# Attention of a two-layer kernel: the order of Pool's and VectorE's work, and who makes the outgoing rows

## The chip, the cores and the metric

The kernel runs on one core of a Trainium2 chip (trn2). Its time is the device time of one execution in microseconds; of several runs the median is given. The profile shows one execution. PE is TensorE, DVE is VectorE, ACT is ScalarE, POOL is GpSimd and SP is SyncE, whose queue issues the transfers.

## What is computed

Two Flamingo layers on 2 x 1024 rows of 256 numbers. Each layer is an attention over 77 context rows with 16 heads of 16 numbers, then a mixture of experts; both are added to the rows behind a tanh gate.

```
x = x + tanh(g_xattn[0]) * L0_xattn(layernorm(x), ctx, ...)   # with output projection Wo, bo
x = x + tanh(g_ffn[0])   * L0_ffn(layernorm(x), ...)          # shared expert + 15 experts, top 3, + layernorm(x)
x = x + tanh(g_xattn[1]) * L1_xattn(layernorm(x), ctx, ...)   # no output projection
x = x + tanh(g_ffn[1])   * L1_ffn(layernorm(x), ...)          # 8 experts, top 2
```

```
q, k, v  = heads of layernorm(x) Wq + bq, ctx Wk + bk, ctx Wv + bv
attn     = softmax(q k^T / 4, over the 77 keys)
out      = attn v
layernorm(x) = (x - mean) / sqrt(var + 1e-5)
```

## The kernel before

The 2048 rows are 16 tiles of 128 rows and stay in SBUF as `x`, float32. Each layer runs four stages one behind the other: attention, routing, experts, combination. The change lies in the attention alone.

The attention is a software pipeline written out by hand. Every engine has its own program, which runs over the same steps n = -3, -2, ... and does in step n its share for several tiles at once. The engines are tied by semaphores alone; each executes its instructions strictly in the written order. In step n:

- Pool makes the **incoming rows** `xn` of tile n + 3: (x - mean) * rstd, the layer norm in front of the attention (L510). The mean and rstd of all 16 tiles are there before the stage starts. `xn` has two buffers.
- PE makes the scores of tile n + 1 (L534), transposes the probabilities of tile n in three rounds (L548), makes the queries of tile n + 2 (L565), transposes the incoming rows of tile n + 3 (L579) and the outgoing rows of an earlier tile (L584), and makes the router's logits (L600) and the product of probabilities and values of tile n (L607). Layer 0 also has the transposes of the attention's output (L555) and its projection (L589).
- ACT exponentiates tile n (L618), copies what PE transposed out of PSUM (L623 to L643) and makes the float16 high half of a piece of expert weights (`weights`, from the float32 `stage`; L647).
- DVE takes the reciprocals and normalises the heads of tile n - 1 (L676, L680), adds the result to `x` (L658), takes the row statistics of the new `x` (L663 to L672), the maxima of the scores of tile n + 1 (L699), subtracts them (the shift, L703), makes the **outgoing rows** `rows_n` (the layer norm behind the attention, which the router and the experts read; L688), the float16 rest of their transposes, the low columns (L694), and the low half of the piece of weights (L710).

`UPD` is how many steps a tile lies behind when its `x` is updated: 2 in layer 0, where the projection stands between, and 1 in layer 1. `OUT` = UPD + 1 is the distance of the outgoing rows, `LOG` = UPD + 2 that of the logits. Between the update and the outgoing rows the rstd is needed: DVE writes the variance (L672, semaphore `mean_done`) and Pool raises it to the power -1/2 (L505, `rstd_done`). L505 stands first in Pool's step, ahead of L510.

In layer 0 (`out_proj`, `shared`) Pool also adds the projection's bias to `x` (L514) and adds the gated outgoing rows to `x` in two operations (L520, L522). In layer 1 Pool has only L505 and L510.

SP loads one piece of weights in step n into `stage[n % 2]`, once DVE has made the low half of piece n - 2 (`w_low`, L489), and behind it stores the outgoing rows of tile n - OUT (L494). L697 to L710 and the loop from L713 are DVE's; L501 to L522 are Pool's.

Of the kernel before, what the change touches and what calls it, by code (L numbers as in the profile page):

```python
# [28 lines left out]
ALU = mybir.AluOpType  # L29
# [7 lines left out]
NT = B * S // P  # L37
# [69 lines left out]
class Build:  # L107
# [323 lines left out]
    def attention(self, L):  # L431

        nc, cfg, ins = self.nc, LAYERS[L], self.ins
        out_proj, E = cfg["out_proj"], cfg["experts"]
# [4 lines left out]
        with ExitStack() as tmp:  # L439
            sb = lambda name, shape, dt: tmp.enter_context(nc.sbuf_tensor(pre + name, shape, dt))  # L440
            psb = lambda name, shape: tmp.enter_context(nc.psum_tensor(pre + name, shape, F32))
            rows_n = sb("rows_n", [P, 2, D], F32)
# [24 lines left out]
            xn_ready, tx_turned, xn_t_ready, q_done, q_t_ready = (sem(x) for x in ("xn_ready", "tx_turned", "xn_t_ready", "q_done", "q_t_ready"))  # L467
# [31 lines left out]
            @block.gpsimd  # L499
            def _(pool):  # L500
                for n in steps:  # L501
                    if inside(n - UPD):
                        c = n - UPD
                        pool.wait_ge(mean_done, c + 1)
                        nc.gpsimd.tensor_tensor(self.rstd[:, c:c + 1], self.rstd[:, c:c + 1], self.half[:, 0:1], ALU.pow).then_inc(rstd_done, 1)  # L505
                    if inside(n + 3):
                        a = n + 3
                        if a >= 2:
                            pool.wait_ge(tx_turned, a - 1)
                        nc.gpsimd.tensor_scalar(xn[:, a % 2, :], self.x[:, a, :], self.mean[:, a:a + 1], self.rstd[:, a:a + 1],  # L510
                                                ALU.subtract, ALU.mult).then_inc(xn_ready, 1)
                        if out_proj:
                            pool.wait_ge(xn_ready, a + 1)
                            nc.gpsimd.tensor_tensor(self.x[:, a, :], self.x[:, a, :], self.bo_row[:], ALU.add).then_inc(bo_added, 1)  # L514
                    if cfg["shared"] and inside(n - OUT):
                        c = n - OUT
                        pool.wait_ge(rows_ready, c + 1)
                        if c >= 1:
                            pool.wait_ge(base_step, 2 * c)
                        nc.gpsimd.tensor_scalar(based[:], rows_n[:, c % 2, :], self.tg[:, 2 * L + 1:2 * L + 2], None, ALU.mult).then_inc(base_step, 1)  # L520
                        pool.wait_ge(base_step, 2 * c + 1)
                        nc.gpsimd.tensor_tensor(self.x[:, c, :], self.x[:, c, :], based[:], ALU.add).then_inc(base_step, 1)  # L522
# [126 lines left out]
            @block.vector  # L649
            def _(dve):  # L650
                def residual(c):
                    if out_proj:
                        dve.wait_ge(proj_done, c + 1)
                        dve.wait_ge(bo_added, c + 1)
                    else:
                        dve.wait_ge(att_done, c + 1)
                    branch = ps_o if out_proj else att[:].rearrange("p h d -> p (h d)")
                    nc.vector.scalar_tensor_tensor(out=self.x[:, c, :], in0=branch, scalar=self.tg[:, 2 * L:2 * L + 1],  # L658
                                                   in1=self.x[:, c, :], op0=ALU.mult, op1=ALU.add).then_inc(x_updated, 1)

                def sums(c):
                    dve.wait_ge(x_updated, c + 1)
                    nc.vector.bn_stats(stats[:, c % 2, :], self.x[:, c, :]).then_inc(sums_done, 1)  # L663

                def spread(c):
                    dve.wait_ge(sums_done, c + 1)
                    nc.vector.bn_aggr(mv1[:, c % 2, :], stats[:, c % 2, :]).then_inc(spread_done, 1)

                def keep_mean(c):
                    dve.wait_ge(spread_done, c + 1)  # L670
                    nc.vector.tensor_copy(self.mean[:, c:c + 1], mv1[:, c % 2, 0:1])
                    nc.vector.tensor_scalar(self.rstd[:, c:c + 1], mv1[:, c % 2, 1:2], EPS, None, ALU.add).then_inc(mean_done, 1)  # L672

                def reciprocals(c):
                    dve.wait_ge(av_done, c + 1)
                    nc.vector.reciprocal(rec[:], ps_av[:, :, HD:HD + 1]).then_inc(rec_done, 1)  # L676

                def heads(c):
                    dve.wait_ge(rec_done, c + 1)
                    nc.vector.tensor_tensor(att[:], ps_av[:, :, 0:HD], rec[:].broadcast_to([P, HEADS, HD]), ALU.mult).then_inc(att_done, 1)  # L680

                def rows_out(c):
                    dve.wait_ge(rstd_done, c + 1)
                    if c >= 2:
                        dve.wait_ge(self.rows_stored[c % 2], 16 * (c // 2))
                        if cfg["shared"]:
                            dve.wait_ge(base_step, 2 * (c - 1))
                    nc.vector.tensor_scalar(rows_n[:, c % 2, :], self.x[:, c, :], self.mean[:, c:c + 1], self.rstd[:, c:c + 1],  # L688
                                            ALU.subtract, ALU.mult).then_inc(rows_ready, 1)

                def columns_low(c):
                    dve.wait_ge(rows_high, c + 1)
                    at = slice(c * P, (c + 1) * P)
                    nc.vector.tensor_tensor(self.xt[:, 1, :, at], ps_tx[:, D:2 * D].rearrange("p (c t) -> p c t", c=DC),  # L694
                                            self.xt[:, 0, :, at], ALU.subtract).then_inc(rows_low, 1)

                def maxima(a):  # L697
                    dve.wait_ge(scores_done, a + 1)
                    nc.vector.tensor_reduce(smax[:, a % 2], scores, AX_X, ALU.max).then_inc(smax_done, 1)  # L699

                def shift(a):
                    dve.wait_ge(smax_done, a + 1)
                    nc.vector.tensor_tensor(probs[:, a % 2].rearrange("p (q h) k -> p q h k", q=NQ), scores,  # L703
                                            smax[:, a % 2].unsqueeze(3).broadcast_to([P, NQ, HQ, KEYS]), ALU.subtract).then_inc(shifted, 1)

                def weight_low(n):
                    e, m = n // 2, n % 2
                    dve.wait_ge(w_high, n + 1)
                    high, low = (self.weights[:, e, w, m * WPART:(m + 1) * WPART] for w in (0, 1))
                    nc.vector.scalar_tensor_tensor(out=low, in0=stage[:, m, :], scalar=WSCALE, in1=high,  # L710
                                                   op0=ALU.mult, op1=ALU.subtract).then_inc(w_low, 1)

                for n in steps:  # L713
                    if out_proj:
                        if inside(n - 2):
                            residual(n - 2)
                        if inside(n - 1):
                            reciprocals(n - 1)
                        if inside(n - 2):
                            sums(n - 2)  # L720
                        if inside(n - 1):
                            heads(n - 1)
                        if inside(n - 2):
                            spread(n - 2)
                            keep_mean(n - 2)
                    elif inside(n - 1):
                        reciprocals(n - 1)
                        heads(n - 1)
                        residual(n - 1)
                        sums(n - 1)  # L730
                    if inside(n + 1):
                        maxima(n + 1)
                    if not out_proj and inside(n - 1):
                        spread(n - 1)
                        keep_mean(n - 1)
                    if inside(n + 1):
                        shift(n + 1)
                    if inside(n - OUT):
                        rows_out(n - OUT)
                        columns_low(n - OUT)  # L740
                    if inside(n):
                        weight_low(n)
                dve.wait_ge(logits_done, NT)
                nc.vector.scalar_tensor_tensor(out=self.logits[:, :, 0:E], in0=ps_l, scalar=1.0 / WSCALE,
                                               in1=self.bg_row[:, 0:E].unsqueeze(1).broadcast_to([P, NT, E]), op0=ALU.mult, op1=ALU.add).then_inc(logits_out, 1)
                dve.wait_ge(logits_out, 1)
# [786 lines left out]
```

## Time and profile before

| what | us |
|---|---|
| median of 3 runs | 925.74 (922.28 to 929.65) |
| the profiled execution | 922.94 |
| its span, first to last instruction | 921.2 |
| attention of layer 0 | about 34 to 180 |
| attention of layer 1 | about 559 to 728 |

The page gives for the whole span: PE busy 767.8 us (83%), DVE 579.7 (63%), ACT 408.1 (44%), POOL 356.1 (39%). The mean granted clock of TensorE is 0.917 of full speed. These shares are means over stages with different limits, so the rows further down are those of single stages and steps. In a row of the timeline the first number is the start in microseconds from the beginning of the span, the second the time it was busy; the brackets at the end give the idle time of the engine before it and whose work ended it.

### The profile page before, as it was taken

Reading aid. Unit: us, or ns where it says so; the run is one execution under the profiler, and the core shown is the slowest. Engines: PE = TensorE matmul, PEld = TensorE weight load, DVE = VectorE, ACT = ScalarE, POOL = GpSimd, SP = SyncE. Lnnn points to the kernel's source line nnn. Section 1 sums busy time; section 2 is a strip of 40 time slices with the busy share of each in tenths; the row PEclk is TensorE's granted clock in tenths of the full one; section 3 lists DMA queues with packets and bytes.
Section 4 is the critical chain, followed back from the end, with each engine's and each line's share of the span. In section 5 each row is a group of like instructions: output and inputs, shape, how many; then the busy total and the mean of one; then the engine's idle time right before and its main releaser. Section 6 shows DMA issues by size and latency. Waiting matters only on the chain. (4 is left out here: it accounts for less than half of the span.)

```text
span 921.2 us, 17197 instructions
## 1 busy us (share of the span) xinstructions
PE 767.8 (83%) x5328; PEld 589.8 (64%) x5328; DVE 579.7 (63%) x1207; ACT 408.1 (44%) x832; POOL 356.1 (39%) x403
## 2 busy tenths in 40 slices
PE   4599998699994999999996795878887429999956
PEld 3487777566662777777774684667766316777735
DVE  2677778699733666666663453666666666666633
ACT  2165665376661444444443232545444114444414
POOL 2524553445442555655562003121111044555520
PEclk9999999899997999999998777997888659999988
DMA  5112222242315554555552721112112301222218
GB/s 154 49 47 86 86 69 77 62 151 92 116 47 177 154 161 162 161 161 160 157 163 90 219 68 46 52 59 85 59 58 85 156 29 59 82 81 81 82 40 274
DMA packets 53344, 96.59 MB, mean 105 GB/s; under 512 B 9382, under 2 KB 32298, under 8 KB 53132
## 3 DMA queue, kind: packets, MB, share of 16 engines
q1 hardware_dynamic: 43564, 69.00, 24.1%
q0 software_dynamic: 9696, 26.49, 8.5%
q8 instruction: 50, 0.82, 0.4%
q14 instruction: 34, 0.28, 0.1%
HBM read 75.88 MB, written 19.58 MB: 104 GB/s over the span
## 5 line engine op out<-in xcount | busy, mean ns | idle before, releaser
L1042 POOL DMA_INDIRECT expert_rows_out<-l_e_y,dest_of_slot x101 | 99.7, 987 | 125.9 <-DVE l_e_y L1170 125.9
L1086 PE MATMUL l_e_ps_y<-weights,l_e_hh 128*128 x808 | 137.9, 273 | 0.4 <-DVE l_e_hl L1161 0.4
L1068 PE MATMUL l_e_ps_h<-weights,l_e_xh 128*128 x404 | 122.7, 386 | 2.2 <-DVE l_e_h_pre L1153 2.0
L1123 ACT CAST l_e_hh<-l_e_ps_t 128x512 f16<-128x512 f32 x101 | 59.2, 586 | 137.6 <-PE l_e_ps_t L1077 137.6
L1037 POOL DMA_INDIRECT l_e_xin<-rows_normalised,row_of_slot x101 | 98.2, 973 | 47.2 <-issue 35.3
L1086 PE MATMUL l_e_ps_y<-weights,l_e_hl 128*128 x404 | 110.1, 273 | 0.0
L505 POOL TENSOR_TENSOR rstd<-rstd,neg_half 128x1 f32<-128x1 f32 x32 | 18.5, 578 | 196.6 <-DVE rstd L672 196.6
L607 PE MATMUL l_ps_ta<-l_vals,weights 128*128 128x102 f32 (+1 forms) x640 | 93.8, 312 | 0.0
L1161 DVE TENSOR_TENSOR l_e_hl<-l_e_ps_t,l_e_hh 128x512 f16<-128x512 f32 x101 | 69.9, 692 | 32.7 <-ACT l_e_hh L1123 32.7
L607 PEld LDWEIGHTS l_ps_ta<-l_vals,weights 128*128 128x128 f32 (+1 forms) x640 | 89.8, 226 | 0.2
L1086 PEld LDWEIGHTS l_e_ps_y<-weights,l_e_hh 128*128 128x128 f16 x808 | 79.1, 98 | 9.0 <-issue 0.9
L1068 PE MATMUL l_e_ps_h<-weights,l_e_xl 128*128 x202 | 77.7, 385 | 0.0
L1111 ACT CAST l_e_xh<-l_e_ps_x 128x256 f16<-128x256 f32 x101 | 37.6, 372 | 71.1 <-PE l_e_ps_x L1059 71.1
L1117 ACT ACTIVATE l_e_h<-l_e_h_pre 128x512 f32<-128x512 f32 x101 | 63.9, 633 | 5.1 <-DVE l_e_h_pre L1153 5.1
L1077 PEld LDWEIGHTS l_e_ps_t<-ident,l_e_h 128*128 128x128 f32 x404 | 50.4, 141 | 19.8 <-ACT l_e_h L1117 0.9
L1153 DVE SCALAR_TENSOR_TENSOR l_e_h_pre<-l_e_ps_h,l_e_b 128x512 f32<-128x512 f32 x62 | 42.9, 692 | 31.3 <-PE l_e_ps_h L1068 31.3
L1433 POOL TENSOR_TENSOR d_hl<-d_h,d_hh 128x512 f16<-128x512 f32 x32 | 44.0, 1376 | 47.9 <-ACT d_hh L1410 47.9
L699 DVE TENSOR_REDUCE l_smax<-l_ps_s 128x16 f32<-128x1232 f32 x32 | 45.9, 1435 | 25.4 <-PE l_ps_s L534 25.0
L1258 PE MATMUL l_c_ps_mix<-weights,l_c_diag 128*128 128x256 f32 x160 | 42.6, 435 | 22.4 <-DMA weights<-expert_rows_out 22.4
L1143 DVE TENSOR_TENSOR l_e_xl<-l_e_ps_x,l_e_xh 128x256 f16<-128x256 f32 x101 | 42.9, 425 | 28.8 <-ACT l_e_xh L1111 22.1
L1077 PE MATMUL l_e_ps_t<-ident,l_e_h 128*128 128x128 f32 x404 | 60.6, 273 | 0.4 <-DVE l_e_hl L1161 0.4
L1068 PEld LDWEIGHTS l_e_ps_h<-weights,l_e_xh 128*128 128x128 f16 x404 | 39.8, 98 | 30.4 <-issue 5.6
(204 smaller groups left out, 1540.3 us busy)
## 6 DMA issues: line engine op xcount, KB each, us to landing
weights<-in_weights SPq DMA_DIRECT2D x32, 512.0 KB, 4.1
l_e_b<-in_biases SPq DMA_DIRECT2D x62, 256.0 KB, 3.4
d_stage<-in_weights SPq DMA_DIRECT2D x18, 512.0 KB, 4.4
weights<-expert_rows_out SPq DMA_DIRECT2D x16, 384.0 KB, 5.4
rows_normalised<-l_rows_n SPq DMA_DIRECT2D x32, 128.0 KB, 1.7
weights<-expert_rows_out SPq DMA_DIRECT2D x16, 256.0 KB, 3.9
weights<-in_biases SPq DMA_DIRECT2D x1, 3072.0 KB, 11.0
x_all<-in_x SPq DMA_DIRECT2D x4, 512.0 KB, 7.1
```

The source lines that it names most:

```text
L607: mm = nc.tensor.matmul(ps_av[:, w0:w0 + VW, :].rearrange("p h e -> p (h e)"), probs_t[0:chunk_rows(c), c, :], vals[0:chunk_rows(c), n // ...
L699: nc.vector.tensor_reduce(smax[:, a % 2], scores, AX_X, ALU.max).then_inc(smax_done, 1)
L1037: nc.gpsimd.indirect_dma_start(xin[:, a % XB, :], None, self.xd, bass.IndirectOffsetOnAxis(ap=self.row_of_slot[:, a:a + 1], axis=0)).then_ ...
L1042: nc.gpsimd.indirect_dma_start(self.yg, bass.IndirectOffsetOnAxis(ap=self.dest_of_slot[:, c:c + 1], axis=0), y[:, c % 2, :], None).then_in ...
L1068: mm = nc.tensor.matmul(ps_h[:], part[:, t % 2, c, :], weight(t, w, c * HID, HID), start=(c == 0 and part is xh and w == 0), stop=(c == DC ...
L1077: mm = nc.tensor.transpose(ps_t[:, c * P:(c + 1) * P], h[:, t % 2, c * P:(c + 1) * P], self.ident[:])
L1086: mm = nc.tensor.matmul(ps_y[:, t % 2, 0:D], part[:, t % 2, c, :], weight(t, w, DC * HID + c * D, D), start=(c == 0 and part is hh and w = ...
L1117: nc.scalar.activation(h[:, t % 2, :], h_pre[:], ACT.Gelu).then_inc(h_ready, 1)
L1123: nc.scalar.copy(hh[:, t % 2].rearrange("p c t -> p (c t)"), ps_t[:]).then_inc(hh_ready, 1)
L1143: nc.vector.tensor_tensor(xl[:, t % 2].rearrange("p c t -> p (c t)"), ps_x[:, t % 2, 0:D], xh[:, t % 2].rearrange("p c t -> p (c t)"), ALU ...
L1161: nc.vector.tensor_tensor(hl[:, t % 2].rearrange("p c t -> p (c t)"), ps_t[:], hh[:, t % 2].rearrange("p c t -> p (c t)"), ALU.subtract).t ...
L1433: self.nc.gpsimd.tensor_tensor(self.hl[:, i % self.HB, :], self.h[:, i % 2, :], self.hh[:, i % self.HB, :], ALU.subtract).then_inc(self.hl ...
```

## The change

Three things, in the attention only. Layer 0 is the case `out_proj`, layer 1 the other.

1. Pool makes the incoming rows before the power, in both layers.
2. The outgoing rows come earlier in a step. In layer 0 DVE makes them ahead of the maxima, not behind the shift. In layer 1 Pool makes them, between the incoming rows and the power, and DVE no longer does.
3. DVE makes the low half of a piece of weights one step later, ahead of the low columns and not behind them.

```diff
             def _(pool):
                 for n in steps:
-                    if inside(n - UPD):
-                        c = n - UPD
-                        pool.wait_ge(mean_done, c + 1)
-                        nc.gpsimd.tensor_tensor(self.rstd[:, c:c + 1], self.rstd[:, c:c + 1], self.half[:, 0:1], ALU.pow).then_inc(rstd_done, 1)
                     if inside(n + 3):
...
+                    if not out_proj and inside(n - OUT):
+                        c = n - OUT
+                        pool.wait_ge(rstd_done, c + 1)
+                        if c >= 2:
+                            pool.wait_ge(self.rows_stored[c % 2], 16 * (c // 2))
+                            pool.wait_ge(tx_turned, n + 2)
+                        nc.gpsimd.tensor_scalar(rows_n[:, c % 2, :], self.x[:, c, :], self.mean[:, c:c + 1], self.rstd[:, c:c + 1],
+                                                ALU.subtract, ALU.mult).then_inc(rows_ready, 1)
+                    if inside(n - UPD):
+                        c = n - UPD
+                        pool.wait_ge(mean_done, c + 1)
+                        nc.gpsimd.tensor_tensor(self.rstd[:, c:c + 1], self.rstd[:, c:c + 1], self.half[:, 0:1], ALU.pow).then_inc(rstd_done, 1)
...
-                for n in steps:
+                for n in range(-3, NT + LOG):
                     if out_proj:
...
                             spread(n - 2)
                             keep_mean(n - 2)
+                        if inside(n - OUT):
+                            rows_out(n - OUT)
                     elif inside(n - 1):
...
                     if inside(n + 1):
                         shift(n + 1)
+                    if inside(n - 1):
+                        weight_low(n - 1)
                     if inside(n - OUT):
-                        rows_out(n - OUT)
                         columns_low(n - OUT)
-                    if inside(n):
-                        weight_low(n)
```

DVE in a steady step of layer 1, before. The row l_att is the heads' normalisation, `weights<-l_ps_s` the shift, `weights<-weights` the low half, `xt_all` the low columns.

```order
L676 RECIPROCAL l_rec<-l_ps_ta 128x16
L680 TENSOR_TENSOR l_att<-l_ps_ta,l_rec 128x256
L658 SCALAR_TENSOR_TENSOR x_all<-l_att,tanh_gates,x_all 128x256
L663 BN_STATS l_stats<-x_all 128x6
L699 TENSOR_REDUCE l_smax<-l_ps_s 128x16
L667 BN_AGGR l_mv<-l_stats 128x2
L671 COPY mean<-l_mv 128x1
L672 TENSOR_SCALAR rstd<-l_mv 128x1
L703 TENSOR_TENSOR weights<-l_ps_s,l_smax 128x1232
L688 TENSOR_SCALAR l_rows_n<-x_all,mean,rstd 128x256
L694 TENSOR_TENSOR xt_all<-l_ps_tx,xt_all 128x2x128
L710 SCALAR_TENSOR_TENSOR weights<-weights 128x1024
```

The same step after the change, where the lines of DVE have numbers that are 8 higher:

```order
L684 RECIPROCAL l_rec<-l_ps_ta 128x16
L688 TENSOR_TENSOR l_att<-l_ps_ta,l_rec 128x256
L666 SCALAR_TENSOR_TENSOR x_all<-l_att,tanh_gates,x_all 128x256
L671 BN_STATS l_stats<-x_all 128x6
L707 TENSOR_REDUCE l_smax<-l_ps_s 128x16
L675 BN_AGGR l_mv<-l_stats 128x2
L679 COPY mean<-l_mv 128x1
L680 TENSOR_SCALAR rstd<-l_mv 128x1
L711 TENSOR_TENSOR weights<-l_ps_s,l_smax 128x1232
L718 SCALAR_TENSOR_TENSOR weights<-weights 128x1024
L702 TENSOR_TENSOR xt_all<-l_ps_tx,xt_all 128x2x128
```

L688's outgoing rows have gone from the step, and the low half now stands between the shift and the low columns.

Pool at the start of layer 1, before:

```order
L510 TENSOR_SCALAR l_xn<-x_all,mean,rstd 128x256 x4
L505 TENSOR_TENSOR rstd<-rstd,neg_half 128x1
L510 TENSOR_SCALAR l_xn<-x_all,mean,rstd 128x256
L505 TENSOR_TENSOR rstd<-rstd,neg_half 128x1
L510 TENSOR_SCALAR l_xn<-x_all,mean,rstd 128x256
```

and after the change:

```order
L506 TENSOR_SCALAR l_xn<-x_all,mean,rstd 128x256 x5
L522 TENSOR_TENSOR rstd<-rstd,neg_half 128x1
L506 TENSOR_SCALAR l_xn<-x_all,mean,rstd 128x256
L517 TENSOR_SCALAR l_rows_n<-x_all,mean,rstd 128x256
L522 TENSOR_TENSOR rstd<-rstd,neg_half 128x1
L506 TENSOR_SCALAR l_xn<-x_all,mean,rstd 128x256
L517 TENSOR_SCALAR l_rows_n<-x_all,mean,rstd 128x256
```

One more tile of incoming rows stands ahead of the first power, and each step has an outgoing tile between incoming rows and power.

## Rows read from the trace of the kernel before

**Rows 1.** windows: us; PE, PEld, DVE, ACT, POOL busy; PEclk; DMA share, GB/s

```profile
65.00:157.00 92.00, 84.67 (x680) 71.65 (x681) 71.01 (x136) 54.88 (x120) 43.96 (x53) 1.00 0.25 79
587.80:705.00 117.20, 94.17 (x666) 80.68 (x664) 78.24 (x144) 56.49 (x119) 20.71 (x23) 0.87 0.21 66
```

**Rows 2.** waits of PE, 560 to 728: us in total, times, longest

```profile
PE l_ps_tx L579 <- POOL l_xn L510: 30.7, 13, 8.2
```

**Rows 3.** timeline of layer 0: PE's outgoing transposes, ACT's copy for the projection

```profile
102.85 0.44 PE L584 MATMUL l_ps_tx<-ident,l_rows_n 128*128 128x128 f32 x2 [0.64 <-DVE l_rows_n L688]
...
152.94 0.41 PE L584 MATMUL l_ps_tx<-ident,l_rows_n 128*128 128x128 f32 x2 [0.95 <-DVE l_rows_n L688]
...
159.80 0.39 ACT L630 COPY l_att_t<-l_ps_o 128x256 f32<-128x256 f32 x1
...
161.33 0.41 PE L584 MATMUL l_ps_tx<-ident,l_rows_n 128*128 128x128 f32 x2 [1.97 <-DVE l_rows_n L688]
```

**Rows 4.** timeline of PE, layer 1: step without and with a wait

```profile
574.12 1.13 PE L565 MATMUL l_ps_tq<-l_xn_t,l_wq 128*128 128x128 f32 x8
...
575.09 0.38 PE L579 MATMUL l_ps_tx<-ident,l_xn 128*128 128x128 f32 x2
...
602.29 0.41 PE L579 MATMUL l_ps_tx<-ident,l_xn 128*128 128x128 f32 x2 [2.32 <-POOL l_xn L510]
...
602.91 2.46 PE L607 MATMUL l_ps_ta<-l_vals,weights 128*128 128x102 f32 x20
...
605.30 1.31 PE L534 MATMUL l_ps_s<-l_keys_bd,l_q_t 64*128 64x308 f32 x8
...
607.96 1.13 PE L565 MATMUL l_ps_tq<-l_xn_t,l_wq 128*128 128x128 f32 x8
```

**Rows 5.** timeline of Pool, layer 1

```profile
581.76 0.56 POOL L505 TENSOR_TENSOR rstd<-rstd,neg_half 128x1 f32<-128x1 f32 x1 [16.23 <-DVE rstd L672]
...
609.19 0.56 POOL L505 TENSOR_TENSOR rstd<-rstd,neg_half 128x1 f32<-128x1 f32 x1 [7.04 <-DVE rstd L672]
...
609.74 1.28 POOL L510 TENSOR_SCALAR l_xn<-x_all,mean,rstd 128x256 f32<-128x256 f32 x1
...
700.51 0.56 POOL L505 TENSOR_TENSOR rstd<-rstd,neg_half 128x1 f32<-128x1 f32 x1 [8.35 <-DVE rstd L672]
```

**Rows 6.** timeline of DVE, layer 1, one step

```profile
603.63 0.42 DVE L694 TENSOR_TENSOR xt_all<-l_ps_tx,xt_all 128x256 f16<-128x256 f32 x1 [1.74 <-ACT xt_all L643]
...
604.59 1.23 DVE L710 SCALAR_TENSOR_TENSOR weights<-weights 128x1024 f16<-128x1024 f32 x1 [0.53 <-ACT weights L647]
...
605.73 0.25 DVE L676 RECIPROCAL l_rec<-l_ps_ta 128x16 f32<-128x16 f32 x1
...
609.02 1.43 DVE L703 TENSOR_TENSOR weights<-l_ps_s,l_smax 128x1232 f32<-128x1232 f32 x1
...
610.37 0.41 DVE L688 TENSOR_SCALAR l_rows_n<-x_all,mean,rstd 128x256 f32<-128x256 f32 x1
```

**Rows 7.** timeline of Pool and DVE in the routing of layer 0

```profile
212.89 3.79 POOL L1433 TENSOR_TENSOR d_hl<-d_h,d_hh 128x512 f16<-128x512 f32 x2 [2.04 <-ACT d_hh L1410]
...
215.59 1.88 DVE L958 TENSOR_TENSOR weights<-weights,l_pair_no 128x744 bf16<-128x744 bf16 x1
...
226.76 0.92 DVE L958 TENSOR_TENSOR weights<-weights,l_pair_no 128x744 bf16<-128x744 bf16 x1
```

**Rows 8.** timeline of PE, the last steps of layer 1

```profile
702.25 0.41 PE L584 MATMUL l_ps_tx<-ident,l_rows_n 128*128 128x128 f32 x2 [1.51 <-DVE l_rows_n L688]
...
710.38 0.66 PE L584 MATMUL l_ps_tx<-ident,l_rows_n 128*128 128x128 f32 x2 [2.79 <-DVE l_rows_n L688]
...
711.04 4.57 PE L607 MATMUL l_ps_ta<-l_vals,weights 128*128 128x102 f32 x20
```

**Rows 9.** issues of transfers, 560 to 730: KB each, median us to landing

```profile
weights<-in_weights SPq DMA_DIRECT2D x15, 512.0 KB, 4.1
```

**Rows 10.** timeline of ACT, layer 1: the high half

```profile
603.49 1.07 ACT L647 ACTIVATE weights<-weights 128x1024 f16<-128x1024 f32 x1
```

## The prediction

> **What bounds the two attention stages now.** I began with the busy time by stage. In the steady part of layer 0 TensorE is busy 84.67 of 92.00 us at a granted clock of 1.00; in that of layer 1 it is busy 94.17 of 117.20 us at 0.87 [rows 1]. The first stretch is 11 tile steps (8.4 us each), the second 12 (9.8 us each), although layer 1 has less to do: no output projection. So TensorE is nearly the bound of layer 0, and something else sets the pace of layer 1. Everything outside these stages is untouched by the diff, and I leave it at its time.
>
> The waits name it. In layer 1 the transposes of the incoming rows (L579) waited 30.7 us in 13 pieces for Pool's L510 [rows 2]; the longest, 8.2, is the start-up. In one steady step: the queries' matmuls (L565) start at 607.96, and L579 should follow 0.97 us later, as it does where nothing is waited for (574.12 to 575.09) [rows 4]. But Pool stands in its power (L505) until DVE has the tile's variance, at 609.19, then makes the incoming rows in 1.28 us, to 611.02 [rows 5]. The incoming rows need none of that: their tile lies four ahead, with mean and spread from long before. TensorE loses (30.7 - 8.2) / 12 = 1.9 us in each step, and the granted clock of 0.87 says that part of what follows runs at 1.2 GHz. Over 12 periods, from 581.76 to 700.51 [rows 5], a step costs 9.90 us.
>
> In layer 0 the wait is another: L584 waits for DVE's outgoing rows, 0.64 us in each of ten steps (102.85 is one), 0.95 in the next and 1.97 in the one after [rows 3]. DVE makes these rows only behind the maxima and the shift, though their spread was ready a step before.
>
> **Layer 0, the sum.** DVE now makes outgoing rows ahead of the maxima. They are there 2.9 us earlier (the shift's 1.43 us, [rows 6], and maxima over as many elements), so L584 follows L579 at once: 10 x 0.64 = 6.4, plus 0.95. In the step of 161.33 the projection behind L584 needs ScalarE's copy, which ends at 159.80 + 0.39 = 160.19 [rows 3], so I take 1.2 of the 1.97. Sum 8.5 us. Against it: the maxima begin up to 0.4 us later. DVE has 6.5 us of work per step (71.01 / 11, [rows 1]) and the step left is 92.00 / 11 - 0.64 = 7.7, so that is covered by 1 us of slack. The low weight half no longer waits for ScalarE's high half of the same step; it costs the same time elsewhere. Pool's new order takes nothing out: the next incoming rows only come earlier, and the power is wanted a step later. Cost of both: nothing, hidden under TensorE; without that cover the 0.4 us per step would eat most of the gain.
>
> **Layer 1, the steady steps.** Three things change. (a) Pool makes the incoming rows first: they are ready some 5 us before L579 wants them. (b) Pool makes the outgoing rows, one more operation of 1.28 us in place of DVE's 0.41 [rows 5, 6]. They are made at the start of a step from the spread of the step before. After the variance Pool has 0.56 + 1.28 + 1.28 = 3.1 us to do, from 609.19 to about 612.3, and TensorE wants both at the L579 of the next step, over 5 us behind that. Nothing waits. (c) The low half (L710) goes behind the shift.
>
> TensorE's step without waits, at the full clock: from L534 to L565 607.96 - 605.30 = 2.66; to L579 0.97; from L579 to the next L534 605.30 - 602.29 = 3.01. Together 6.64 us [rows 4]. DVE's, start to start: 610.37 - 605.73 = 4.64 from the reciprocals to the end of the shift; L710 604.59 to 605.73 = 1.14; L694 0.42 [rows 6]. Together 6.2, without L688. So DVE would be hidden by only 0.4 us.
>
> Two things can use this up. One is Pool beside DVE. DVE's shift ends at 610.37, where L710 would now start; Pool's L510 runs to 611.02. Would L710 wait for it? Elsewhere a DVE operation with two SBUF inputs does: L958 takes 0.92 us alone and 1.88 beside two Pool tensor_tensors that end at 216.68 [rows 7]. Yet beside Pool's L510 DVE's L688 took 0.41, its usual time [rows 6]. If L710 waits, that is 0.65 us per step, and 0.15 for the residual beside the outgoing rows: 6.2 + 0.8 = 7.0. If not, 6.64. L510 is the same kind of operation as here, so I stay nearer to the low end: **6.75 us per step**. The Trainium skill (GPSIMD Engine Reference, Key points) says that GpSimd shares its SBUF interfaces with VectorE, with contention where VectorE's instruction runs in a 2-port mode or has two SBUF inputs. By that rule the low half would collide in every step, and the sum would be 3 us worse; L958 agrees with it, L688 does not.
>
> The other is the load of the next half weight. It now starts one step later: the buffer is free only when L710 has read it, about 0.3 us before the next step begins, and landing takes 4.1 us [rows 9]. ScalarE wants the piece some 5 us into the step (its L647 stands at 603.49, 1.2 us behind L579, [rows 4, 10]). Margin about 1 us. I cost it at nothing; a landing of 6 us would cost about 0.5 us per step.
>
> And the clock: layer 0, with gaps of 0.64 us per step, kept 1.00 [rows 1]; the new layer 1 has shorter ones. I take the full clock. Gain: 118.75 - 12 x 6.75 = 37.8 us.
>
> **Layer 1, the last steps.** Behind 700.51 the waits on outgoing rows are 1.51 and 2.79 us, and the multiplication by the values behind the second took 4.57 us at the low clock [rows 8] where it takes 2.46 at the full one [rows 4]. I count 1.5 + 2.3 (of the 2.79 I leave 0.5 to ScalarE's copies of the probabilities, which stand before the same transposes) + 2.1 = 5.9. The last two tiles end in a chain of DVE, Pool, TensorE and ScalarE: outgoing rows cost 0.9 us more on Pool, but the one of the last tile is no longer queued behind the low columns of the tile before. I count zero, between -1 and +1.
>
> **The sum**: 8.5 + 37.8 + 5.9 = 52 us. The profiled execution took 922.94 us (span 921.2), so it would take 871; the median of three runs was 925.74, 2.8 above it, which would give 873.5. I forecast 872, and for this case 867 to 878.
>
> **Rivals.**
> 1. *DVE or the weight load becomes the bound of layer 1*, at about 7.5 us per step: DVE loses 0.8 us to Pool and 0.5 more to late weights. 12 x 0.75 = 9 us less gain: 881. For it: only 0.4 us of slack on DVE, 1 us on the load. Against: the 0.41 of L688. Chance 0.13.
> 2. *The clock still falls*. Of the 9.90 us per step, 6.64 are work and (30.7 - 8.2) / 12 = 1.87 the wait [rows 2]; the other 1.39 is what the low clock costs. If the short gaps that remain are enough for that, it stays: 12 x 1.3 = 16 us less gain, 888. Against: layer 0 at 1.00. Chance 0.07.
> 3. *The wait moves instead of going*: L584 waits for Pool's outgoing rows, because these stand behind the incoming ones and behind the wait for the store of two tiles before, and waits as long as L579 did: 6.64 + 1.87 = 8.5 us per step, 12 x 1.75 = 21 us less, 893. The store is 128 KB and is issued a step and a half earlier, which speaks against it. Chance 0.04.
> 4. *Slower than before*: DVE and Pool exclude each other in all they do. Then a step of layer 0 is 6.5 + 4.0 (43.96 / 11 of Pool, [rows 1]) = 10.5 instead of 8.4, 12 x 2.1 = 25 us more; one of layer 1 is 6.2 + 3.1 = 9.3 plus 1.39 of low clock, 10.7 instead of 9.90, 10 us more; 5.9 come back at the end: 923 + 25 + 10 - 6 = 952. It decides from where DVE waits for about seven tenths of Pool's time. DVE's shift at 609.02 kept its 1.43 us with Pool's power and incoming rows beside it [rows 5, 6], so this has 0.03.
> 5. *The change does little* (within 1%, about 9 us, which is what a measurement of this kernel can tell from no change): only layer 0 gains. 0.02.
>
> The forecast keeps 0.71. The range of 8 in 10 takes in the first case whole, rival 1 and the nearer part of 2, and some 4 us below the case's own low end if Pool's relief starts earlier than I count: **863 to 884**. Faster by over 1%: 0.95; within: 0.02; slower: 0.03.
>
> **What the new profile would show.** Right: a period of 6.6 to 7.0 us between Pool's powers in layer 1, granted clock near 1.00 there, no wait of L579 for Pool, and no wait of L584 in the steady steps of either layer; layer 0 at 7.7 us per step. DVE's low half at 1.23 us means no collision; at 1.6 to 1.9 us, the 7.0. ScalarE's high half waiting for a DMA would show the late load. Wrong: a new releaser in front of L579, L584 or L548 with over 0.7 us per step, or a clock under 0.95 in the steady part of layer 1; then the gain of layer 1 is mis-sized, not that of layer 0.

## The result, and the profile after

The changed kernel took 862.31 us (median of 4 runs, 858.71 to 864.10) beside 926.84 of the kernel before (4 runs): ratio 0.9303, 95% interval 0.9251 to 0.9355. It is faster, as forecast, but by 64.5 us, not 54, and the median lies 0.7 us below the range.

The page of the changed kernel, part 1 (busy us, share of the span, instructions):

```profile
PE 746.0 (87%) x5328; PEld 571.4 (66%) x5328; DVE 569.0 (66%) x1191; ACT 405.5 (47%) x832; POOL 388.2 (45%) x419
```

The windows of the changed kernel (us; PE, PEld, DVE, ACT, POOL busy; PEclk; DMA share, GB/s): the steady part of layer 0, that of layer 1, and layer 1's last steps.

```profile
65.00:146.00 81.00, 81.00 (x669) 70.83 (x670) 67.56 (x132) 53.40 (x120) 46.30 (x51) 1.00 0.28 88
577.10:649.60 72.50, 71.27 (x613) 61.51 (x612) 66.65 (x122) 50.90 (x110) 36.66 (x33) 1.00 0.33 101
649.60:671.00 21.40, 14.54 (x136) 12.20 (x135) 16.32 (x34) 10.48 (x20) 8.95 (x8) 0.88 0.31 93
```

In both steady parts PE is now busy nearly all the time (81.00 of 81.00 and 71.27 of 72.50 us), at the full granted clock (2.4 GHz). In [rows 1] it was busy 84.67 of 92.00 us, and 94.17 of 117.20 at 0.87.

To see where the time went I cut both profiled executions at Pool's first incoming rows and at its first instruction of the routing:

| stretch, us | before | after | gain | forecast |
|---|---|---|---|---|
| start, to layer 0's attention | 34.71 | 34.39 | 0.3 | 0 |
| attention of layer 0 | 146.21 | 135.09 | 11.1 | 8.5 |
| between (unchanged code) | 378.35 | 379.62 | -1.3 | 0 |
| attention of layer 1 | 169.33 | 122.26 | 47.1 | 43.7 |
| rest (unchanged code) | 192.6 | 190.9 | 1.7 | 0 |

The whole gain lies in the two attentions. PE's waits, 545 to 671 in the changed kernel (us in total, times, longest), the first four:

```profile
PE l_ps_tx L587 <- POOL l_xn L506: 8.2, 1, 8.2
PE l_ps_tx L592 <- POOL l_rows_n L517: 4.4, 2, 4.0
PE l_ps_s L542 <- DVE weights L711: 1.8, 1, 1.8
PE l_ps_tx L592 <- ACT weights L635: 1.0, 2, 0.5
```

L587 is the old L579 [rows 2] and L592 the old L584. (Line numbers belong to a kernel: in some of the kernels below these two keep the old numbers, in those where Pool's program has grown they have the new ones.) Its 8.2 at the start stayed; the 12 waits of the steps are gone, and none took their place before the last tiles. One step of layer 1 in the changed kernel, PE (start, us busy):

```profile
617.22 2.46 PE L615 MATMUL l_ps_ta<-l_vals,weights 128*128 128x102 f32 x20
619.60 1.31 PE L542 MATMUL l_ps_s<-l_keys_bd,l_q_t 64*128 64x308 f32 x8
...
622.26 1.13 PE L573 MATMUL l_ps_tq<-l_xn_t,l_wq 128*128 128x128 f32 x8
623.23 0.38 PE L587 MATMUL l_ps_tx<-ident,l_xn 128*128 128x128 f32 x2
623.45 0.38 PE L592 MATMUL l_ps_tx<-ident,l_rows_n 128*128 128x128 f32 x2
```

From L542 to L573 2.66 us, to L587 0.97, as in [rows 4]. The step is 6.60 us.

DVE and Pool beside each other, the same kernel:

```profile
609.79 1.43 DVE L711 TENSOR_TENSOR weights<-l_ps_s,l_smax 128x1232 f32<-128x1232 f32 x1
609.96 0.56 POOL L522 TENSOR_TENSOR rstd<-rstd,neg_half 128x1 f32<-128x1 f32 x1 [3.12 <-DVE rstd L680]
610.51 1.22 POOL L506 TENSOR_SCALAR l_xn<-x_all,mean,rstd 128x256 f32<-128x256 f32 x1
611.14 1.22 DVE L718 SCALAR_TENSOR_TENSOR weights<-weights 128x1024 f16<-128x1024 f32 x1
611.72 1.73 POOL L517 TENSOR_SCALAR l_rows_n<-x_all,mean,rstd 128x256 f32<-128x256 f32 x1
...
613.10 0.26 DVE L684 RECIPROCAL l_rec<-l_ps_ta 128x16 f32<-128x16 f32 x1 [0.41 <-PE l_ps_ta L615]
```

DVE's low half (L718) starts 0.63 us into Pool's incoming rows and takes its usual 1.22. Pool's outgoing rows (L517), begun under it, take 1.73 where they take 1.22 elsewhere. Pool still idles 3.12 us per step, so that costs nothing. DVE idles 0.41.

### The profile page after: what moved, and what is told of

It is laid out like the page before. It is cut to its first block and busy times, and to the rows that moved or that the text cites. A ratio compares the mean times of both kernels' runs of the same rounds, so it can differ in the third digit from the quotient of the medians.

```text
span 862.3 us, 17197 instructions
## 1 busy us (share of the span) xinstructions
PE 746.0 (87%) x5328; PEld 571.4 (66%) x5328; DVE 569.0 (66%) x1191; ACT 405.5 (47%) x832; POOL 388.2 (45%) x419
## 5 line engine op out<-in xcount | busy, mean ns | idle before, releaser
L615 PE MATMUL l_ps_ta<-l_vals,weights 128*128 128x102 f32 (+1 forms) x640 | 78.0, 278 | 0.0
L615 PEld LDWEIGHTS l_ps_ta<-l_vals,weights 128*128 128x128 f32 (+1 forms) x640 | 74.2, 192 | 0.2
L522 POOL TENSOR_TENSOR rstd<-rstd,neg_half 128x1 f32<-128x1 f32 x32 | 21.3, 667 | 113.9 <-DVE rstd L680 106.4
```

What stands on the lines that cost most here:

```text
L615: mm = nc.tensor.matmul(ps_av[:, w0:w0 + VW, :].rearrange("p h e -> p (h e)"), probs_t[0:chunk_rows(c), c, :], vals[0:chunk_rows(c), n // ...
```

## The experiments

Each stretch below is that of the table. "Steady" are the 12 periods of layer 1 between Pool's first and thirteenth power there (before 118.75 us, after 78.58). A clean period is one whose matmuls all ran at the full clock. The experiments ran in three groups, and the kernel before took 924.22, 920.04 and 918.93 us in them (926.84 beside the changed kernel). So a difference of under 1% between groups is settled neither by medians nor by ratios, and the stretches of the profiled executions decide.

### Pool's order alone (before + one move)

```diff
                 for n in steps:
-                    if inside(n - UPD):
-                        ...
                     if inside(n + 3):
...
+                    if inside(n - UPD):
+                        ...                    # the power, now behind the incoming rows
```

> The kernel before with the new order on Pool alone (incoming rows ahead of the power, both layers). Theory A, two waits side by side in layer 1: Pool's incoming rows (ready 611.02) and DVE's outgoing rows (ready 610.78) come at almost the same time, and the wait of L579 hides that of L584. Taking the first away leaves the second: about 0.5 us per step of layer 1 gained, the clock still falls, 5 to 8 us in all, ratio about 0.993; layer 0 the same. Theory B, the wait for the incoming rows was the whole cost of layer 1: 12 x (1.87 + 1.39) = 39 us gained, ratio 0.957.

904.08 us, ratio 0.9767 (0.9705 to 0.9829): 20.1 us less, where I had expected 5 to 8. Layer 0 did not move (146.39, steps of 8.33); layer 1's attention gave 14.8 us. Its steady part took 103.03 us, 15.7 less. PE's waits in this kernel, 555 to 728:

```profile
PE l_ps_tx L584 <- DVE l_rows_n L688: 22.4, 16, 2.7
PE l_ps_tx L579 <- POOL l_xn L506: 8.2, 1, 8.2
```

The wait for incoming rows is gone, but L584, the next transposes, now waits for DVE's outgoing rows. The clean period fell from 8.88 to 8.34 as expected; the rest of the gain I had not expected. It is clock: 7 of 12 periods took the clean 8.34 or 8.35, where before 3 had taken 8.87 or 8.88, and the granted clock over the 12 is 0.90.

### Early outgoing rows alone (before, DVE makes them ahead of the maxima, both layers)

```diff
+                    if inside(n - OUT):
+                        rows_out(n - OUT)
                     if inside(n + 1):
                         maxima(n + 1)
...
                     if inside(n - OUT):
-                        rows_out(n - OUT)
                         columns_low(n - OUT)
```

> The kernel before with the outgoing rows ahead of the maxima on DVE, in both layers. Layer 0: the whole gain of the change there, a step of 7.47 us instead of 8.33, 11 us. Layer 1: L579 still waits for Pool, and the variance comes 0.35 us later than before, so theory A says 0.3 to 0.4 us more per step, 4 to 5 us lost; together 6 us gained, ratio 0.993. If layer 0 gained by Pool's order or by the later low half, it stays at 8.33 here.

904.38 us, ratio 0.9781 (0.9746 to 0.9815), 19.8 us less where I had expected 6. Layer 0: 135.12 us and steps of 7.47, the change's whole gain there. Layer 1's steady part became *longer*, 124.02 us: three periods of 10.0 to 10.5, then clean ones of 9.15 in turn with ones of about 11.35, at the low clock in part. From its timeline:

```profile
615.72 0.56 POOL L505 TENSOR_TENSOR rstd<-rstd,neg_half 128x1 f32<-128x1 f32 x1 [7.36 <-DVE rstd L672]
616.27 1.22 POOL L510 TENSOR_SCALAR l_xn<-x_all,mean,rstd 128x256 f32<-128x256 f32 x1
617.64 0.41 PE L579 MATMUL l_ps_tx<-ident,l_xn 128*128 128x128 f32 x2 [2.34 <-POOL l_xn L510]
617.88 0.38 PE L584 MATMUL l_ps_tx<-ident,l_rows_n 128*128 128x128 f32 x2
```

L579 holds PE here, and the outgoing rows ahead of the maxima put DVE's variance, on which Pool's power waits, later. Layer 1 gained 6.3 us behind the steady part instead, and 2.0 ahead of it, where kernels with the same start differ by as much. The profiled execution has 11.1 and 3.0 us less in the two attentions; what is left of the 19.8 is no work of the attentions.

### Both moves, nothing else (rows stay on DVE, low half stays where it was)

The two diffs above together.

> The kernel before with two moves only: Pool's power behind the incoming rows, and DVE's outgoing rows ahead of the maxima in both layers; outgoing rows stay on DVE, the low half stays at the end of the step. Theory (the two moves carry the whole gain, each is worth little without the other in layer 1, because the wait moves to the other of L579 and L584): 858 to 863 us, steps of 6.6 us in layer 1, L1 attention 120 us. Alone the moves gained 16.1 and 16.9 us against their kernel before, 2.2 and 2.1 us per step at most; together they should gain about 60. Rival (the parts add up, and the rest came from the relief of DVE): 885 to 892 us, steps of 7.5 us and more.

(The 16.1 and 16.9 in that text are set against other runs; against their own runs of the kernel before the single moves gained 20.1 and 19.8 us.)

862.96 us, ratio 0.9388 (0.9345 to 0.9431), 56.0 us less. Its window of the steady part:

```profile
573.60:645.80 72.20, 70.97 (x614) 61.17 (x614) 69.87 (x133) 50.66 (x110) 18.35 (x21) 1.00 0.32 101
```

Steps of 6.60 and 6.61 from the fifth on, 78.72 us in all. **The two moves carry the gain.** Alone they moved the steady part by -15.7 and +5.3 us, together by -40.0. The ratio is 0.9388 beside the change's 0.9303, but the medians (862.96 and 862.31) agree, and so do the attentions: 134.94 and 120.73 us here, 135.09 and 122.26 with the change. The two ratios differ because their kernels before do (918.93 and 926.84).

The reason is that a step of layer 1 had two loops through the same heads. The first is L607, DVE's heads and statistics, the power, the incoming rows, L579, and back to L607. In the kernel before, L607 starts at 602.91 and DVE's reciprocals at 605.73, the power at 609.19, the incoming rows end at 611.02 [rows 4, 5, 6], and then

```profile
611.17 0.65 PE L579 MATMUL l_ps_tx<-ident,l_xn 128*128 128x128 f32 x2 [2.08 <-POOL l_xn L510]
```

L607 follows L579 by 0.62 us (602.29 to 602.91): 8.88 us from L607 to L607. The second loop is L607, DVE's statistics, maxima, shift and outgoing rows, L584, L607. It shows in the kernel with Pool's order alone:

```profile
611.17 2.46 PE L607 MATMUL l_ps_ta<-l_vals,weights 128*128 128x102 f32 x20
613.99 0.25 DVE L676 RECIPROCAL l_rec<-l_ps_ta 128x16 f32<-128x16 f32 x1
618.63 0.40 DVE L688 TENSOR_SCALAR l_rows_n<-x_all,mean,rstd 128x256 f32<-128x256 f32 x1
619.09 0.44 PE L584 MATMUL l_ps_tx<-ident,l_rows_n 128*128 128x128 f32 x2 [1.52 <-DVE l_rows_n L688]
619.52 2.46 PE L607 MATMUL l_ps_ta<-l_vals,weights 128*128 128x102 f32 x20
```

8.35 us from L607 to L607. PE's own work is 6.60. The longer loop sets the pace, and each move cuts one. DVE, busy 69.87 of 72.20 us, had just room for it.

### Outgoing rows on Pool behind the power (before + one part of the change)

```diff
+                    if not out_proj and inside(n - OUT):   # Pool, behind its incoming rows; the power stays first
+                        ...
+                        nc.gpsimd.tensor_scalar(rows_n[:, c % 2, :], ...)
...
-                        rows_out(n - OUT)
+                        if out_proj:
+                            rows_out(n - OUT)
```

> The kernel before with the outgoing rows of layer 1 on Pool, behind the incoming rows; the power stays first. Theory A: the wait for the incoming rows stays as it was, 0 to 3 us gained (ratio 0.997 to 1.0), layer 0 the same. Theory C, DVE's 0.4 us and its chain carry part of layer 1: 12 x 0.4 = 5 us gained.

941.12 us, ratio 1.0131 (1.0069 to 1.0193): 1.3% slower, where I had expected 0 to 3 us gained or at most 5. The steady part took 131.44 us, 10.95 per step.

```profile
617.36 1.22 POOL L510 TENSOR_SCALAR l_xn<-x_all,mean,rstd 128x256 f32<-128x256 f32 x1
618.57 1.22 POOL L521 TENSOR_SCALAR l_rows_n<-x_all,mean,rstd 128x256 f32<-128x256 f32 x1
618.73 0.41 PE L587 MATMUL l_ps_tx<-ident,l_xn 128*128 128x128 f32 x2 [0.89 <-POOL l_xn L510]
619.84 0.44 PE L592 MATMUL l_ps_tx<-ident,l_rows_n 128*128 128x128 f32 x2 [0.70 <-POOL l_rows_n L521]
```

Both transposes wait, one behind the other, for two operations that wait for the power.

### The whole change, but the power first

```diff
+                    if inside(n - UPD):
+                        ...                    # the power, back ahead of the incoming rows
                     if inside(n + 3):
```

> The change with Pool's old order, the power ahead of the incoming rows. Layer 0 keeps 7.47 us (the incoming rows are ready 0.4 us before L587 wants them), and layer 1 goes back to the pattern of the kernel before with outgoing rows on Pool: 9.7 us per step at the full clock and 11 to 12 at the low one, 50 us slower than the change, about 914. If the gain of layer 1 came from relieving DVE instead, it stays near 862.

936.6 us, ratio 1.018 (1.0105 to 1.0256). Layer 0 kept its gain (135.76, steps of 7.47); the steady part of layer 1 took 140.53 us. PE's waits, 545 to 728, and a window of the steady part:

```profile
PE l_ps_tx L592 <- POOL l_rows_n L521: 20.5, 14, 3.4
PE l_ps_tx L587 <- POOL l_xn L510: 16.0, 12, 1.7
```

```profile
590.00:700.00 110.00, 86.45 (x510) 72.09 (x508) 56.97 (x103) 43.03 (x91) 31.38 (x27) 0.75 0.17 55
```

The position of one Pool instruction decides the case: layer 1's attention takes 196.23 us with it in front and 122.26 behind. I had expected about 914 us, from 9.7 us per step at the full clock and 11 to 12 at the low one, 50 us more than the change in all. The clean periods took 9.92 and 9.93, but the clock granted here was 0.75 and nine of twelve periods took 11.5 to 13.1 us: 62 us more in the steady part, and 13.5 more behind it.

### The later low half: alone, and taken out of the change

```diff
                     if inside(n - OUT):
                         ...
                         columns_low(n - OUT)
-                    if inside(n):
-                        weight_low(n)
+                    if inside(n - 1):
+                        weight_low(n - 1)
```

> The kernel before with the low half of the weights one step later, at the same place in the step. It takes away only DVE's wait for ScalarE (23.2 us in total before). Theory A: DVE does not bound a step, 0 to 2 us gained. Theory C, that wait delays DVE's chain: 0.5 us per step in both layers, 12 us gained, ratio 0.987.

> The change without its third part: the low half of the weights stays at the end of its own step. Theory A, parts 1 and 2 carry the gain and DVE has slack: the steps stay at 7.47 and 6.60 us, the time within 2 us of the changed kernel (about 862; ratio to before 0.932). Pool's outgoing rows then no longer start beside a running low half and take 1.22 us, not 1.73. Theory C, the later low half is needed, since DVE must not wait for ScalarE: DVE bounds layer 1 at about 7.1 us per step, 6 us slower than the change.

Alone: 919.46 us, ratio 0.992 (0.9893 to 0.9947), but the attentions of its profiled execution took 149.37 and 169.38 us, nothing gained there (+3.2 and 0.0). That execution was the slowest of the five (925.43 us), so it can't show where the others are 0.8% faster; whether the later low half brings that much alone stays open. Without it the change took 858.72 us, ratio 0.9325 (0.9273 to 0.9378), steady part 78.41: no slower than the change. I had expected Pool's outgoing rows to fall back to 1.22 us there. They did so in every other step only; in the steady steps they met the low half at its new place, and either they or it took longer:

```profile
612.82 1.22 POOL L517 TENSOR_SCALAR l_rows_n<-x_all,mean,rstd 128x256 f32<-128x256 f32 x1
613.08 1.37 DVE L718 SCALAR_TENSOR_TENSOR weights<-weights 128x1024 f16<-128x1024 f32 x1 [0.42 <-ACT weights L655]
...
619.58 2.26 POOL L517 TENSOR_SCALAR l_rows_n<-x_all,mean,rstd 128x256 f32<-128x256 f32 x1
619.68 1.23 DVE L718 SCALAR_TENSOR_TENSOR weights<-weights 128x1024 f16<-128x1024 f32 x1 [0.27 <-ACT weights L655]
```

### The change with its outgoing rows on DVE

In layer 1 too DVE makes them ahead of the maxima; Pool keeps only the new order; the low half stays late.

> The change with the outgoing rows of layer 1 on DVE ahead of the maxima, not on Pool. Theory A: DVE has 0.41 us of idle time per step of layer 1 in the changed kernel and takes 0.34 more, so a step stays at 6.6 to 6.7 us, and the end of the layer gets 1 to 2 us shorter: 860 to 863. Theory D, moving the rows to Pool is what frees DVE: layer 1 at 6.9 us or more, 4 us or more slower than the change.

861.5 us, ratio 0.9335 (0.9282 to 0.9388), steps of 6.61, the whole steady part 78.9 us beside 78.58. That Pool makes these rows is worth nothing here.

### The ends

The first incoming tile of each layer on DVE, in the first kernel upon the change (with layer 1's last outgoing tile on DVE too, ahead of the last low half), in the second upon the two moves.

> The change, and DVE makes the first incoming tile of each layer and the last outgoing tile of layer 1, this one ahead of the last low half. The power of the last tile then takes 0.56 instead of 1.47 us, since no low half runs beside its start, and the rows 0.41 instead of 1.22: 1.7 us at the end of layer 1, 0.8 at the start of each layer. 3.3 us less than the change in the traces, about 859. If the start of a layer hangs on something else than the first incoming tile, only the 1.7.

> The same two moves, and the first incoming tile of each layer's attention is made by DVE, which is idle there. Theory: 0.5 us in layer 1 (as in e8_ends_on_dve: 27.05 to 26.48), nothing visible in layer 0, so 0.5 us below e9_order_and_rows_dve, too little for the medians; the stages' own times should show it. Rival: DVE comes to that tile late in layer 1 as it does in layer 0, and nothing is gained.

857.68 us, ratio 0.9298 (0.9237 to 0.9359), and 862.28 us, 0.9379 (0.9335 to 0.9424). The last outgoing tile shows a gain. In the changed kernel it was the last chain of the stage:

```profile
665.69 1.47 POOL L522 TENSOR_TENSOR rstd<-rstd,neg_half 128x1 f32<-128x1 f32 x1 [2.02 <-DVE rstd L680]
667.26 1.22 POOL L517 TENSOR_SCALAR l_rows_n<-x_all,mean,rstd 128x256 f32<-128x256 f32 x1
668.63 0.66 PE L592 MATMUL l_ps_tx<-ident,l_rows_n 128*128 128x128 f32 x2 [4.03 <-POOL l_rows_n L517]
```

and in the first of the two kernels:

```profile
662.26 0.56 POOL L525 TENSOR_TENSOR rstd<-rstd,neg_half 128x1 f32<-128x1 f32 x1 [2.03 <-DVE rstd L683]
662.86 0.41 DVE L699 TENSOR_SCALAR l_rows_n<-x_all,mean,rstd 128x256 f32<-128x256 f32 x1 [0.35 <-POOL rstd L525]
663.18 1.22 DVE L721 SCALAR_TENSOR_TENSOR weights<-weights 128x1024 f16<-128x1024 f32 x1
```

From the first power to the routing 100.34 became 98.57 us, 1.8 less. The first tile shows none that can be told from chance: from the statistics ahead of layer 1 (Pool's power over 16 columns) to its first power it was 26.20 us with the two moves and 26.97 with the tile on DVE, but 27.05 with the change and 26.48 in the first of the two kernels, and kernels with the tile on Pool lie between 25.2 and 27.6. The six kernels with both moves so far have a mean steady step of 6.5 to 6.6 us and medians from 857.7 to 863.0, which can't be told apart; no version clearly beats the change.

### The collision by itself

```diff
-                    nc.vector.scalar_tensor_tensor(out=low, in0=stage[:, m, :], scalar=WSCALE, in1=high, ...)
+                    nc.vector.tensor_scalar(low, stage[:, m, :], WSCALE / 4096.0, None, ALU.mult)
```

> The change, where DVE's low half reads one input from SBUF instead of two: the piece's high half is not subtracted, so the low halves of the experts' weights are not those of the reference. One row to read: Pool's outgoing rows L517, which start while the low half runs and took 1.73 us instead of 1.22. Theory A (Pool is held up by a DVE operation that reads two SBUF operands): 1.22 us in every steady step. Theory B (any long DVE operation on SBUF that is running holds up a Pool operation that starts under it): 1.6 to 1.8 us for as long as the low half lasts. The whole time stays at 858 to 864 us in both, since Pool has slack.

859.34 us (one run), steps of 6.60. This kernel leaves out the subtraction of the high half, so that its low halves of the weights are not the reference's; it serves for the timeline alone. The rows:

```profile
611.59 1.56 POOL L506 TENSOR_SCALAR l_xn<-x_all,mean,rstd 128x256 f32<-128x256 f32 x1
612.22 0.68 DVE L718 TENSOR_SCALAR weights<-weights 128x1024 f16<-128x1024 f32 x1
...
613.14 1.22 POOL L517 TENSOR_SCALAR l_rows_n<-x_all,mean,rstd 128x256 f32<-128x256 f32 x1
```

The low half now takes 0.68 us and is over before L517 starts, so L517's 1.22 decides nothing. But the incoming rows, already running when it starts, take 1.56 instead of 1.22, every step.
## Why the prediction was right and where it was wrong

**The mechanism was right, the sizes were not.** L579 waited in layer 1 for a power it did not need and L584 for rows made too late; with both gone PE sets the pace of both layers (windows above), at the full clock, with no new wait in the steady steps. Forecast and measurement differ by 9.7 us: 6.0 in the two attentions, 0.7 in unchanged code, the other 3 in the step from a profiled execution to a median. In the attentions two terms of the sum failed: layer 0's 8.5, which was 11.1, and the 6.75 us per step of layer 1, which were 6.55. Both missed to the same side.

**Layer 0: the term "10 x 0.64" failed.** The ten steps gave 8.45 us, mostly 0.86 and not 0.64 each; the last two gave 2.4 where I had 2.15. The idle time shown in front of L584 [rows 3] counts from the modelled end of L579, but two transposes that follow at once overlap. In the trace of before the row ahead of the first of [rows 3] is

```profile
101.83 0.38 PE L579 MATMUL l_ps_tx<-ident,l_xn 128*128 128x128 f32 x2
```

so L584 started 1.02 us behind L579. In the changed kernel:

```profile
105.66 0.38 PE L587 MATMUL l_ps_tx<-ident,l_xn 128*128 128x128 f32 x2
105.88 0.38 PE L592 MATMUL l_ps_tx<-ident,l_rows_n 128*128 128x128 f32 x2
```

0.22 us. The wait cost 0.80 from start to start, not 0.64; 0.06 more came from what follows. The run with Pool's order alone says the same: 1.52 us shown in front of L584, 8.34 - 6.60 = 1.74 lost. I had the rows for this (for layer 1 I did go by starts).

**Layer 1, steady: the 6.75 us per step were too many.** It was 78.58 us, 6.55 per step. Ten periods were 6.60 to 6.62, so my sum of starts (6.64) held and the 0.11 for a collision was wrong; the two make 1.4 us in ten steps. The first two were 6.15 and 6.37, where the pipeline is not yet full; I had 12 alike, 1 us. Low clock had cost less and waits more than I split (clean periods of before: 8.88, so 2.3 of waits and 1.0 of clock, not 1.87 and 1.39), which the sum did not notice.

**The collision went the other way.** I asked whether DVE's low half would wait for Pool. It did not; Pool waited for it, 0.51 us in L517, and Pool has the slack. The Trainium skill (SBUF — State Buffer, "SBUF: two separate sides") has it that between a VectorE operation with two SBUF inputs and a GpSimd operation that reads SBUF, the one that starts first holds the shared port pair for its whole instruction and the other fully blocks. By that rule the low half at 611.14 would end at 611.73 + 1.22 = 612.95; it ended at 612.36. L517 at 611.72 would end at 612.36 + 1.22 = 613.58; it ended at 613.45, nearly so. The measurements decide: the second engine was held up in one of these two cases only. The 0.41 us of L688, which I had set against such a wait, were the wrong row for it: L688 reads one tensor from SBUF, the low half two, so that I stayed near the low end was in part luck.

**Late weights:** ScalarE's high half waited for its load once, at the end of the stage (0.93 us at 662.16), never in the steady steps. No wait of PE goes back to it; it cost nothing, as forecast.

**The last steps** gave 6.3 us (28.09 to 21.76 from the thirteenth power to the routing), against 5.9 + 0. The chain of the last tiles, which I had costed at zero, was not all needed: the last tile waited 4.03 us for Pool's rows, and the kernel with that tile on DVE was 1.8 us shorter.

**The rivals.** 1 (7.5 us per step) and 2 (low clock) did not occur. 4 did not either: DVE kept its durations. 3, the wait that moves to L584, is what Pool's order alone does: 8.34 us per clean step and 8.59 in the mean, so that my 8.5 was about right for DVE's rows. With Pool's rows behind the power both transposes wait, and the mean step was 10.95 and 11.71 us in the two kernels that have them; for those I priced it far too low, at the full clock. It was absent from the change only because both moves were made. What I never weighed is that parts of the change might bring nothing: without the rows on Pool, and without the later low half, the change is as fast, and in layer 1 early rows without Pool's order lengthen the steady part.

**From one execution to the median.** From the profiled 922.94 the sum gave 870.7; the measured differences make 864.0 (the profiled execution took 864.10). I had placed the forecast 1.3 above the sum because the median of before was above its profiled run; the median of after lies 1.8 below its own. Between profiled executions the unchanged middle stage took from 371.6 to 379.6 us, with identical code. What makes it vary stays open. It is as large as the range's distance to its low end (9 us), and it should have been in the range.

## What to carry to other kernels

When an in-order engine waits in a step, list every loop that leads from that engine back to itself, with its length: a cut moves the pace to the next longest, so a move that is worthless or harmful alone can be half of a large gain. In an in-order program put whatever does not need a late small operation (here a power of 128 numbers) ahead of it. Price a wait from start to start against a step without it, not by the idle time shown before a pipelined matmul, and allow for the clock that returns when the gaps go: 8.88 us clean, 9.90 in the mean, 6.60 without gaps.

## What the runs showed of the hardware

- A tensor_scalar on 128x256 takes 1.22 to 1.28 us on Pool and 0.40 on DVE. Beside a DVE operation on SBUF Pool's took 1.56 (one input, 0.68 us long, begun 0.63 later), 1.73 (two inputs, 0.64 us of overlap), 2.26 (two inputs, begun 0.10 later), but 1.22 where the two-input operation began 0.26 later, which then took 1.37 instead of 1.23, and 1.22 where it began 0.63 later, which kept its own 1.22. Which of the two gives way follows no simple rule in these rows; it is left open.
- Pool's power of 128x1 took 1.47 us instead of 0.56 under the low half.
- In the whole change with the power first a clean period of 9.92 us is 3.3 us longer than a step without waits (6.60). The mean period, 11.7 us at a granted clock of 0.75, is 5.1 longer. So the low clock cost another 1.8 us, over half as much as the waits themselves.
